# A two-layer decoder on one core: weights and context laid out turned in memory, later weights split in pieces, the context's low part made by VectorE

### Which function is being tuned?

```python
def reference(x, ctx_1024, ...):
    x = x + _L0_attn_ref(_layernorm(x), in_proj_w, conv_w, ..., out_proj_w, ...)
    x = x + _L0_xattn_ref(_layernorm(x), ctx_1024, ctx_1024, Wq, bq, Wk, bk, Wv, bv, Wo, bo)
    x = x + _L0_ffn_ref(_layernorm(x), wf, uf, bf, wi, ui, bi, wc, uc, bc, wo, uo, bo, in_c)
    x = x + _L1_attn_ref(_layernorm(x), w_q, w_k, w_v, w_o, g)
    x = x + _L1_xattn_ref(_layernorm(x), ctx_1024, ctx_1024, Wq, bq, Wk, bk, Wv, bv)
    x = x + _L1_ffn_ref(_layernorm(x), gate_w, lb_bias, expert_gate_w, expert_up_w, expert_down_w, ...)
    return x
# the cross attention of layer 1
    q = jnp.einsum('bsd,ed->bse', query, Wq) + bq
    k = jnp.einsum('bsd,ed->bse', key, Wk) + bk
    v = jnp.einsum('bsd,ed->bse', value, Wv) + bv
    probs = jax.nn.softmax(jnp.einsum('bqe,bke->bqk', q, k) / 16, axis=-1)
    return jnp.einsum('bqk,bke->bqe', probs, v)
```

### What does the change do?

A function on the host lays out the inputs: weights turned, side by side in the order of their place in the core's memory; small vectors and rows spread over partitions; `x` with the row index first; each context tile turned. No arithmetic is done there. In the start the TensorE transposes of weights are gone: weights are loaded in place or into a buffer, and split. Layer 1's small weights are loaded and split in the first steps of layer0. The experts' weights come in 64 pieces of 120 columns, one per step of layer1: ScalarE makes the high part of a piece, VectorE the low one. The context is no longer turned on TensorE. In layer0 ScalarE and VectorE make its high and low parts from the loaded tile, by an instruction of their own each; in layer1 the loaded tile is the operand of the key and value projections.

```diff
 # start
-                for p in range(PAIRS_OF_X):
-                    turn(p)
-                    w0[1](e, jobs_of(p))
+                for p in range(PAIRS_OF_X):
+                    turn(p)
...
+                e.wait_ge(S["x_loaded6"], 16)
+                e.dma_start(w0p[:, 0:2560], plain_in[:, 0:2560]).then_inc(S["in_loaded"], 16)
+                e.dma_start(staged[:, 0:1024], split_in[:, 0:1024]).then_inc(S["out_loaded"], 16)
+                e.dma_start(staged[:, 1024:3072], split_in[:, 1024:3072]).then_inc(S["cross_loaded"], 16)
+                e.dma_start(w0p[:, 2560:6144], plain_in[:, 2560:6144]).then_inc(S["forget_loaded"], 16)
 # layer0
                 def load_context(b):
-                    if past(b): e.wait_ge(S["c_tr"], b)
+                    if past(b): e.wait_ge(S["c_clo"], b)
                     e.dma_start(c_ctx_, tile(ctx, b)).then_inc(S["c_ctx"], 16)
...
                 def c_transpose(b):
                     e.wait_ge(S["c_xn"], b + 1)
-                    e.wait_ge(S["c_ctx"], 16 * (b + 1))
                     if past(4 * b): e.wait_ge(S["c_exp"], 4 * b - 1)
-                    for c in range(4):
-                        src = (c_xn_ if c < 2 else c_ctx_)[:, (c % 2) * P:(c % 2) * P + P]
-                        last = e.transpose(bank[3][:, c * P:c * P + P], src, ident)
+                    for c in range(2):
+                        last = e.transpose(bank[3][:, c * P:c * P + P], c_xn_[:, c * P:c * P + P], ident)
                     last.then_inc(S["c_tr"], 1)
...
+                def c_context(b):
+                    e.wait_ge(S["c_ctx"], 16 * (b + 1))
+                    if past(b): e.wait_ge(S["c_kv"], b)
+                    e.activation(c_T[:, 0, 2:4], c_ctx_.rearrange("p (k t) -> p k t", k=2), ACT.Copy).then_inc(S["c_chi"], 1)
...
-                        lo("c_", b, c_T[:, 1], bank[3][:, :].rearrange("p (k t) -> p k t", k=4), c_T[:, 0])
+                        lo("c_c", b, c_T[:, 1, 2:4], c_ctx_.rearrange("p (k t) -> p k t", k=2), c_T[:, 0, 2:4])
+                        lo("c_", b, c_T[:, 1, 0:2], bank[3][:, 0:D].rearrange("p (k t) -> p k t", k=2), c_T[:, 0, 0:2])
...
+                def late_weights():
+                    e.dma_start(w1p[:, :], late_in).then_inc(S["l1_late"], 16)
+                    e.dma_start(c_PT[:, 0:2 * NQ + 2 * D], heads_in).then_inc(S["l1_heads"], 16)
+                    e.dma_start(w_gate[:, :, :], gate_in).then_inc(S["l1_gate"], 16)
 # layer1
+                def load_weights(b):
+                    if past(b): e.wait_ge(S["w2_lo"], b)
+                    e.dma_start(w_piece, experts_in[b] if isinstance(b, int) else experts_in[ds(b, 1)].rearrange("o p n -> p (o n)"))\
+                        .then_inc(S["w2_load"], 16)
+
                 def load_context(b):
-                    if past(b): e.wait_ge(S["d_tr"], b)
+                    if past(b): e.wait_ge(S["d_vmm"], b)
                     e.dma_start(d_ctx_, tile(ctx, b)).then_inc(S["d_ctx"], 16)
 
                 def step(i):
                     b = i
                     if live(b):
                         load_output(b)
                     b = i - 2
                     if live(b):
+                        load_weights(b)
+                    b = i - 2
+                    if live(b):
                         load_context(b)
...
-                for j in range(len(wide)):
-                    e.wait_ge(S[f"w2_load{j % 4}"], 32 * (j // 4 + 1))
-                    if j >= 4: e.wait_ge(S["w2_lo"], j - 3)
-                    for o, half in enumerate(halves[j % 4]):
-                        for c in range(2):
-                            last = e.transpose(bank[1 + j % 4][:, (2 * o + c) * P:(2 * o + c) * P + P], half[:, c, :], ident)
-                    last.then_inc(S["w2_tr"], 1)
-                e.wait_ge(S["w2_lo"], len(wide))
...
                 def d_transpose(b):
                     e.wait_ge(S["d_xn"], b + 1)
-                    e.wait_ge(S["d_ctx"], 16 * (b + 1))
...
-                    for c in range(4):
-                        src = (d_xn_ if c < 2 else d_ctx_)[:, (c % 2) * P:(c % 2) * P + P]
-                        last = e.transpose(bank[5][:, c * P:c * P + P], src, ident)
+                    for c in range(2):
+                        last = e.transpose(bank[5][:, c * P:c * P + P], d_xn_[:, c * P:c * P + P], ident)
                     last.then_inc(S["d_tr"], 1)
 
                 def d_project(b):
                     e.wait_ge(S["d_xcT"], b + 1)
+                    e.wait_ge(S["d_ctx"], 16 * (b + 1))
                     for c in range(4):
-                        last = project32_T(e, bank[5][:, c * P:c * P + P], d_T[:, 2 * (c // 2):2 * (c // 2) + 2, :],
+                        last = project32_T(e, bank[5][:, c * P:c * P + P], d_T if c < 2 else d_cT,
                                            w_dq if c < 2 else w_dk, (c % 2) * P)
                     last.then_inc(S["d_qk"], 1)
                     if past(b): e.wait_ge(S["d_x5"], b)
-                    project32(e, bank[6][:, 0:D], d_T[:, 2:4, :], w_dv, 2, 0, D).then_inc(S["d_vmm"], 1)
+                    project32(e, bank[6][:, 0:D], d_cT, w_dv, 2, 0, D).then_inc(S["d_vmm"], 1)
...
+                def weights_high(b):
+                    e.wait_ge(S["w2_load"], 16 * (b + 1))
+                    e.activation(w1r[:, ds(b * NPIECE, NPIECE)], w_piece, ACT.Copy)\
+                        .then_inc(S["w2_hi"], 1)
...
+                def weights_low(b):
+                    e.wait_ge(S["w2_hi"], b + 1)
+                    e.tensor_tensor(w1r[:, ds(b * NPIECE + NW, NPIECE)], w_piece, w1r[:, ds(b * NPIECE, NPIECE)].bitcast(F32), ALU.subtract)\
+                        .then_inc(S["w2_lo"], 1)
 # host
+        "x": x.transpose(1, 0, 2).reshape(P, nb * D),
+        "ctx": ctx.reshape(nb, P, 2, P).transpose(0, 3, 2, 1).reshape(nb, P, D),
```

More of the change, by code:

```diff
@@ L90 @@
     "start": """
[L91 to L94, removed]
+        halved bias_rows_ready bo2_mm start_state bv_hi bv_lo expA_ready
+        dt_loaded small_loaded in_loaded out_loaded cross_loaded forget_loaded w_hi w_lo w_half
+        q_zero q_wdt q_sums q_tr q_xT q_dt q_held q_dtT
         p_chain p_stats p_min p_act p_nd p_cum p_cumT p_kept
@@ L125, in decoder @@
 def decoder(nc, args, xo_dram, cum_dram, table, out):
[L126 to L131, removed]
+    x, ctx, small_in, rows_in, dt_in, plain_in, split_in, late_in, heads_in, gate_in, experts_in, dbv = args
+    NB = ctx.shape[0]
     NT = NB * E
@@ L164, in tile, with pipeline @@
             return dram[b] if isinstance(b, int) else dram[ds(b, 1)].rearrange("o t d -> t (o d)")
-        def pipeline(eng, lag, step, at=None, once=None, tail=None):
+        def pipeline(eng, lag, step, once={}, tail=None):
             for i in range(lag + 1):
                 step(i)
-                if i == at:
-                    once()
+                if i in once:
+                    once[i]()
             with eng.Fori(lag + 1, NB) as i:
@@ L261, in decoder @@
         lbb = small_cols("lbb", E)
+        nwc = small_cols("nwc", 4)
         bqk_row = rows[:, 0:2 * D]
@@ L282, in wr @@
             return a
[L284 to L349, removed]
         def settled(e):
@@ L403, in decoder @@
         w_rxo = plain_view(w0p, 5632, 2, D)
[L408 to L430, removed]
         CHUNK = max(1, NB // 8)
@@ L443, in decoder @@
         PAIRS_OF_X = NB // 2
[L444 to L456, removed]
+        staged = work[:, 2048:2048 + 3072]
+        out_raw = staged[:, 0:1024].rearrange("p (k n) -> p k n", k=4)
+        cross_raw = [(view, staged[:, at:at + 2 * n].rearrange("p (k n) -> p k n", k=2))
+                     for view, at, n in ((w_cq, 1024, D), (w_ckv, 1536, 2 * D), (w_co, 2560, D))]
         def heads_of(a):
@@ L468, in _ @@
             def _(e):
+                e.dma_start(w_dt[:, :, :], dt_in).then_inc(S["dt_loaded"], 16)
                 e.dma_start(const[:, :], table[:, 0:C_END]).then_inc(S["const_loaded"], 16)
[L470 to L476, removed]
-                                 (dbq, d_bq.rearrange("(j p) -> p j", p=P)),
-                                 (dbk, d_bk.rearrange("(j p) -> p j", p=P)),
-                                 (lbb, lb_bias.partition_broadcast(P)),
-                                 (gate_stage, gate_w)):
-                    with nc.allow_non_contiguous_dma(reason="small vectors, once"):
-                        e.dma_start(dst, src).then_inc(S["l1_small"], 16)
-                w0[0](e, LATE)
+                e.dma_start(small[:, :], small_in).then_inc(S["small_loaded"], 16)
+                e.dma_start(rows[:, :], rows_in).then_inc(S["small_loaded"], 16)
+                e.wait_ge(S["x_loaded6"], 16)
[3 more added lines that the diff above has]
+                e.dma_start(w0p[:, 2560:6144], plain_in[:, 2560:6144]).then_inc(S["forget_loaded"], 16)
                 e.wait_ge(S["p_kept"], 1)
@@ L531, in _ @@
                 e.wait_ge(S["const_loaded"], 16)
```

(215 more changed lines are left out.)

55 lines of the change are left out of this document (19 added, 36 removed).

### What does the profiler show before the change?

How to read it: one execution, slowest core, us unless ns; L and a number is a source line. 1 busy time by engine, 2 the same in 40 slices (tenths; PEclk the granted TensorE clock), 3 DMA queues, 4 the chain that set the end, 5 groups by cost and what they waited for, 6 DMA issues and landing times. The chain is left out here.

```text
span 3377.6 us, 90628 instructions
## 1 busy us (share of the span) xinstructions
PE 3063.2 (91%) x27055; PEld 2659.3 (79%) x27056; DVE 2647.7 (78%) x7594; ACT 2264.3 (67%) x8249; POOL 699.0 (21%) x889
## 2 busy tenths in 40 slices
PE   7699999999999999999998698999898999599998
PEld 5578888888888888888887577777777777487998
DVE  6578888888888888888885577777777777787776
ACT  4467777777777777777775577777777777243333
POOL 2122222222222222222221011111111111033333
PEclk8699999999999999999999799999999999799999
DMA  6111111111111111111110200000000000023443
GB/s 192 41 37 51 44 41 41 43 43 52 41 41 41 43 48 47 41 41 41 43 53 10 61 20 16 19 16 19 16 19 16 19 16 16 9 105 116 134 138 89
DMA packets 132601, 161.83 MB, mean 48 GB/s; under 512 B 28355, under 2 KB 95856, under 8 KB 132528
## 3 DMA queue, kind: packets, MB, share of 16 engines
q1 hardware_dynamic: 120272, 126.38, 12.6%
q0 software_dynamic: 12256, 34.53, 2.8%
HBM read 102.85 MB, written 61.53 MB: 49 GB/s over the span
## 5 line engine op out<-in xcount | busy, mean ns | idle before, releaser
L784 ACT ACTIVATE work<-bank,att 128x128 f32<-128x128 f32 x2048 | 722.2, 378 | 72.2 <-DVE att L774 66.2
L784 ACT ACTIVATION_READ_ACCUMULATOR work<-bank,att 128x1 f32 x2048 | 445.9, 218 | 0.0
L361 POOL TENSOR_TENSOR tiny<-tiny,const 128x1 f32<-128x1 f32 x384 | 212.3, 553 | 1034.9 <-DVE tiny L379 1029.6
L774 DVE TENSOR_REDUCE att<-bank 128x4 f32<-128x512 f32 x512 | 334.5, 685 | 98.3 <-PE bank L767 93.6
L1265 DVE SCALAR_TENSOR_TENSOR work<-work,small 128x127 f32<-128x127 f32 (+2 forms) x1152 | 317.3, 344 | 74.4 <-ACT work L1105 70.0
L767 PEld LDWEIGHTS bank<-work 32*128 32x128 f32 x4096 | 253.9, 189 | 107.7 <-issue 75.3
L803 PE MATMUL bank<-const,work 128*128 128x128 f32 x2048 | 318.3, 279 | 22.3 <-ACT work L784 18.3
L767 PE MATMUL bank<-work 32*128 32x128 f32 x4096 | 302.5, 286 | 20.8 <-ACT work L1150 2.5
L803 PEld LDWEIGHTS bank<-const,work 128*128 128x128 f32 x2048 | 239.2, 142 | 62.1 <-ACT work L784 39.0
L181 PE MATMUL bank<-w1r,workr 128*128 (+2 forms) x802 | 267.6, 334 | 0.4 <-issue 0.2
L181 PE MATMUL bank<-w0r,workr 128*128 128x256 f32 (+1 forms) x640 | 215.6, 337 | 35.7 <-DVE workr L1245 32.8
(11 more groups left out here) (354 smaller groups left out, 8125.6 us busy)
## 6 DMA issues: line engine op xcount, KB each, us to landing
work<-decay_sums SPq DMA_DIRECT2D x128, 256.0 KB, 3.2
work<-pair_rows SPq DMA_DIRECT2D x91, 258.0 KB, 2.6
pair_rows<-extra SPq DMA_DIRECT2D x128, 182.0 KB
work<-in_ctx SPq DMA_DIRECT2D x128, 128.0 KB, 2.0
x_res<-in_x POOLq DMA_DIRECT2D x8, 1024.0 KB, 17.6
recurrence_out<-r_xo_ SPq DMA_DIRECT2D x64, 128.0 KB, 1.7
work<-recurrence_out SPq DMA_DIRECT2D x64, 128.0 KB, 2.0
out_dram<-work POOLq DMA_INDIRECT x91, 2.4
```

Source lines behind the costliest of these rows:

```text
L361: e.tensor_tensor(y_, x_, const[:, C_ROOT:C_ROOT + 1], ALU.pow).then_inc(S[pre + "_rs"], 1)
L774: e.tensor_reduce(a_nm[:, 4 * g:4 * g + 4], sc_banks[g % 2][:, :].rearrange("p (h k) -> p h k", k=P), AX.X, ALU.max, negate=True).then_inc ...
L784: last = e.activation(Pb[g % 2][:, c * P:c * P + P], sc_banks[g % 2][:, c * P:c * P + P], ACT.Exp, bias=a_nm[:, 4 * g + c:4 * g + c + 1], ...
```

### How fast was the old version?

| | before |
|---|---|
| median of the timed runs | 3378.09 us (3377.26 to 3385.45) |
| profiled execution: own time, span | 3379.38 us, 3377.6 us |
| TensorE busy in the span | 3063.2 us (91%) |
| VectorE busy | 2647.7 us (78%) |
| ScalarE busy | 2264.3 us (67%) |
| mean granted TensorE clock | 0.969 |
| 100 us in layer0: TensorE, VectorE, ScalarE busy | 96.50, 85.94, 78.14 us |
| 100 us in layer1: TensorE, VectorE, ScalarE busy | 90.52, 74.67, 75.34 us |

### What happened to the run time?

The kernel now needs 6.3% more time.

| | before | after |
|---|---|---|
| median of the timed runs | 3381.77 us (3377.26 to 3386.41) | 3593.19 us (3583.56 to 3605.26) |
| ratio, 95% interval | | 1.0627 (1.0587 to 1.0666) |
| span of the profiled execution | 3377.6 us | 3586.5 us |
| start | 84.2 us | 63.0 us |
| layer0 | 1781.8 us | 1783.6 us |

The change makes the kernel 6.3% slower. Stages are told apart by the first VectorE instruction of layer0, layer1 and route. The start gains 21.2 us, layer0 nothing, layer1 loses 227.5 us.

The account below looks back on a forecast made before the run. Engines in lockstep over 64 tiles, TensorE busiest in both layers, its savings counting only where no other wait replaces them. 3378 + 115 - 19 - 14 - 13 = 3447, said as 3445 us; range 3380 to 3485, slower 0.81.

Parts of the forecast that it names:

- the output load late: Layer1: recurrence output lands at about 2319.25, 2.07 us after VectorE wanted it, in some 60 tiles; +115 us taken.
- the price of that delay: Layer1: the delay closes a loop and every tile pays it; +124 us, taken as +115 since some may hide.
- The start without its weight transposes: Start: weight transposes go, 0.60 us in the late steps, by 32 steps about 19 us saved.
- Layer1 without the experts' weight transposes at its beginning: Layer1's beginning: first projection and first row transpose stand 21.84 us apart; 14 us taken back.
- the saving of two transposes per tile: Layer0: context's two transposes, about 0.30 us by 64 tiles, 19 us at most; 13 taken for added ScalarE and VectorE instructions.
- The strongest way to another outcome: Layer1: output load not late after all, time about 3313 us; faster by over 0.3% was given 0.15.
- layer1's own transposes: Layer1: 19 us saved too, only if the output load is not late.

### Why the prediction had the cause right and the size wrong

Main cause of the outcome: in layer1 the load of the recurrence output stands in SyncE's order behind the context's load. The change frees the context's buffer only when the value projection has read it, which in a step of the kernel before ends 4.6 us later than the transposes that freed it there. The output is then issued 1.02 us after that projection and used 2.07 us later, and TensorE stands still for 2.00 us until VectorE has made its operand from it. In that idleness its granted clock falls too. With the loads of the context and of the weight piece moved behind that of the output, and all else of the change left, the kernel took 3365.5 us instead of 3593.2: 228 us hang on the order. The kernel before with nothing but the later wait went from 3380 to 3567 us.

- The forecast had the output load late: issued 1.01 us behind the projection, 2.0 us to land, 2.07 us too late for VectorE in each of some 60 tiles, +115 us in all. The trace after shows 1.02 and 2.07 us. VectorE stood idle for 3.66 us in the step looked at, longer than forecast, but TensorE, whose wait is what a step pays, for 2.00 us, and the wait by itself came to 121 us. This step held.
- The step that failed is the price of that delay. The forecast charged the delay alone, with all matmuls as fast as before. But TensorE stands still in it, and its granted clock falls to 0.50: in one step after 2.0 us idle and 0.9 us of work, for 3.4 us of unbroken work. Over 900 us of layer1 the mean clock was 0.87 instead of 0.98. With four matmuls put into the wait, 1.9 us of otherwise useless work, it was 0.98 again and the kernel took 3486.4 us, 107 us less, with the load as late as ever. So the loss of 228 us is 121 us of waiting and 107 us of slower matmuls. The Trainium skill, "TensorE: Matmul & The Clock Gate", section "HAM oscillation — how this bites in real kernels", describes a loop that waits for a DMA in every tile, falls back to the lower clock in the wait and begins its next tile at it, every time. The trace agrees in part: the lower clock comes back again and again, but of three waits in a row the work behind the first had 0.9 us at the full clock, behind the second it was at the lower one at once, and behind the third it had the full clock, with the slow stretch ahead of that wait.
- The start without its weight transposes was forecast 19 us shorter and is 21.2 us shorter; how much of it is the transposes and how much the other loads was not tried. Layer1 without the experts' weight transposes at its beginning was forecast to begin its row transposes 14 us earlier, and they come 15.07 us earlier. With the loads in the other order, though, layer1 as a whole took 1042.0 us against 1043.7 before: the gain was given back in its steps, 15.60 us in the mean against 15.38. Past its first few steps, layer1 takes 15.3 us for a step at the full clock in both kernels; the one with the loads in the other order has eight more steps in which the clock fell (seven of 16.73 us, one of 18.36), 13 us together. Why it fell there stays open.
- Layer0 was forecast 13 us shorter and is 1.8 us longer: the saving of two transposes per tile was mis-sized. They are 0.24 us less by their rows (0.62 and 0.38 us), but the weight load behind them waits for ScalarE's copy out of PSUM, 0.23 us per tile. Before, too, that copy ended only 0.05 us ahead of this load, so the two transposes had lain in time in which the copy was still running. TensorE was 96% busy and still not what a step waited for at that place. No run of layer0 with that copy moved was made.
- The strongest way to another outcome, that the output load is not late after all, was put at 3313 us, with 19 us of layer1's own transposes saved too. With the loads in the other order the kernel took 3365.5 us, 14 us faster than before and not 65. There too the transposes filled a gap: without them TensorE waits 0.44 us per step for ScalarE's copies of the queries.

In sum, by the stages of the trace: -21.2 in the start, +1.8 in layer0, +227.5 in layer1, +0.8 behind it, which is +208.9 us of span. The forecast was +69 us and the measured times differ by 211. Of the 142 us between, 107 are the clock, which it did not price, 15 and 14 are the two savings that did not come, in layer0 and at layer1's beginning, 6 the wait, and 2 go the other way in the start; that adds up to 140.

### What carries over to other kernels?

When a buffer gets a later last reader, look at every load that is issued behind it on the same engine: it inherits the wait, although nothing in the data ties the two. Order a queue's loads by when they can go, not by where they were first written. And if TensorE is made to wait in every step of a loop, price the wait twice, once as time and once as the lower clock that can come with it, which here cost nearly as much (107 against 121 us). A saving on TensorE counts only if the instruction behind it has nothing else to wait for.

### What did the runs show of the hardware?

With a stall of some 2 us in each step (19.2 us in the mean), the mean granted clock of layer1 was 0.87 where the kernel before had 0.98. Matmuls whose result is overwritten at once, put into the stall, brought it back to 0.98 and made the kernel 107 us faster than the same kernel without them. Seven of them, 2.83 us and so longer than the stall, gave back 55.8 us. The same stall of 1.9 us in the kernel before lowered the clock to 0.91 only. A step of layer1 with a mean clock of 0.90 took 16.73 us, the step before it at the full clock 15.31 us.
